# The activations are handed over transposed as well, and the on-chip transposes of them are dropped

**Profiler page.** One profiled execution on the slowest core, in us unless ns is written; L12 is line 12 of the kernel. 1 busy time (PEld: TensorE's weight loads), 2 busy tenths in 40 slices (PEclk: granted clock), 3 DMA queues, 4 the chain that ended last, 5 costly groups with the idle time before them and its releaser, 6 DMA issues.

```text
span 1206.5 us, 19552 instructions
## 1 busy us (share of the span) xinstructions
PE 1183.5 (98%) x6770; PEld 1034.6 (86%) x6770; DVE 905.8 (75%) x2483; ACT 629.6 (52%) x1449; POOL 517.1 (43%) x468
## 2 busy tenths in 40 slices
PE   9999999999999999999999999999999999999997
PEld 8998989898989898988888888988888885578986
DVE  5777777777777777888788977776777689968633
ACT  5555545455445455566454544454454454559663
POOL 3435344435353444366353536353435256210155
PEclk9999999999999999999999999999999999999999
DMA  8343434333343343448352424342433359545672
GB/s 276 78 89 79 90 78 89 83 84 88 73 102 66 81 90 82 109 140 213 71 102 61 101 66 107 73 95 48 101 74 86 60 122 299 199 137 182 193 237 87
DMA packets 250865, 135.53 MB, mean 112 GB/s; under 512 B 191680, under 2 KB 224448, under 8 KB 250768
## 3 DMA queue, kind: packets, MB, share of 16 engines
q1 hardware_dynamic: 244592, 122.50, 41.5%
q10 hardware_dynamic: 5760, 10.49, 2.5%
q0 software_dynamic: 416, 1.31, 0.4%
HBM read 79.20 MB, written 8.91 MB: 73 GB/s over the span
## 4 chain that ended last, share of the span: by engine, by line
PE 79%; DVE 10%; DMA 4%; ACT 3%; POOL 2%; issue 2%; ACTq 0%; POOLq 0%; SPq 0%; DVEq 0%
PE proj L1493 42%; PE y L1493 13%; PE o L1493 9%; PE s L1493 8%; DMA turned<-prob 3%; PE tp L1493 3%; DVE works L2161 1%; PE s L1501 1%; ACT arena L1796 1%; DVE arena L2030 1%; PE o L1501 1%; DVE prob L2079 1%; DVE prob L2081 1%; DVE yacc L2116 1%; PE proj L1501 1%
## 5 line engine op out<-in xcount | busy, mean ns | idle before, releaser
L1493 PE MATMUL proj<-arena 128*128 128x256 f32 (+1 forms) x3504 | 640.3, 333 | 2.0 <-DVE arena L2030 0.8
L1493 PEld LDWEIGHTS proj<-arena 128*128 128x128 f32 x3504 | 532.2, 190 | 63.8 <-DVE arena L2030 4.0
L2393 POOL TENSOR_SCALAR arena<-turned 128x384 fp32r<-128x384 f16 (+1 forms) x256 | 280.0, 1098 | 441.6 <-DMA turned<-prob 386.4
L1796 ACT ACTIVATE arena<-proj 128x256 fp32r<-128x256 f32 (+1 forms) x256 | 124.7, 488 | 192.4 <-PE proj L1493 162.8
L2383 POOL TENSOR_TENSOR arena<-wraw,arena 128x1024 fp32r<-128x1024 f32 x73 | 175.3, 2403 | 108.4 <-ACT arena L1796 108.2
L1493 PE MATMUL y<-arena 128*128 128x512 f32 x816 | 209.9, 393 | 1.3 <-DVE yacc L2116 1.3
L2030 DVE TENSOR_TENSOR arena<-proj,arena 128x512 fp32r<-128x512 f32 (+1 forms) x256 | 140.4, 552 | 77.0 <-ACT arena L1796 75.7
L1853 ACT ACTIVATE arena<-turned 128x384 fp32r<-128x384 f16 (+1 forms) x256 | 126.4, 495 | 115.9 <-DMA turned<-prob 112.6
L1493 PE MATMUL o<-arena 128*128 128x256 f32 (+2 forms) x966 | 171.0, 303 | 5.6 <-POOL arena L2393 3.0
L1493 PEld LDWEIGHTS y<-arena 128*128 128x128 f32 x816 | 148.9, 188 | 30.3 <-DVE yacc L2116 2.8
L1493 PEld LDWEIGHTS o<-arena 128*128 128x128 f32 x966 | 148.7, 189 | 18.7 <-issue 2.2
(11 more groups left out here) (175 smaller groups left out, 981.9 us busy)
## 6 DMA issues: line engine op xcount, KB each, us to landing
wraw<-in_L_attn_Wv SPq DMA_DIRECT2D x16, 512.0 KB, 3.6
wraw<-in_L_attn_Wo SPq DMA_DIRECT2D x16, 512.0 KB, 4.0
wraw<-in_L_attn_Wq SPq DMA_DIRECT2D x15, 512.0 KB, 3.7
wraw<-in_L_attn_Wk SPq DMA_DIRECT2D x15, 512.0 KB, 3.9
turned<-prob SPq DMA_TRANSPOSE x256, 2.8
y_dram<-yacc ACTq DMA_DIRECT2D x16, 256.0 KB, 4.0
out<-works ACTq DMA_DIRECT2D x16, 256.0 KB, 4.2
wraw<-in_L_ffn_wq SPq DMA_DIRECT2D x8, 512.0 KB, 4.8
```

Of the source, the lines that this page charges most:

```text
L1493: ins = e.matmul(out_ap, l[a], r[b], start=first and i == 0 and j == 0, stop=final and i == n - 1 and j == 2, skip_group_check=skip)
L1796: e.activation(dst, src, ACT.Copy).then_inc(*S_.inc(*name, "hi"))
L2393: e.tensor_scalar(strided(pT[1], js[0] * 3 * P + (i - js[0] + 1) * P, 2 * P, n, P), tT[i % 2][:, n:2 * n, :], 1.0 / PROB_SCALE, None, ALU. ...
```

**Old kernel.**

| what | before |
|---|---|
| time, median of 3 (range) | 1208.47 us (1208.13 to 1209.53) |
| profiled execution, its own time / its span | 1208.62 us / 1206.5 us |
| TensorE busy | 1183.5 us, 98% |
| VectorE busy | 905.8 us, 75% |
| ScalarE busy | 629.6 us, 52% |
| GpSimd busy | 517.1 us, 43% |
| DMA | 135.53 MB, mean 112 GB/s |
| chain that ended last | 79% TensorE, 10% VectorE, 4% DMA |

**Reference program.**

```python
def _L0_attn_ref(hidden_states, Wq, Wk, Wv, Wo):
    q = split_heads(hidden_states @ Wq)      # (2, 1024, 512) @ (512, 2048)
    k = split_heads(hidden_states @ Wk)
    v = split_heads(hidden_states @ Wv)
    scores = einsum('bhsd,bhtd->bhst', q, k) * scaling + mask
    out = einsum('bhst,bhtd->bhsd', softmax(scores), v)
    return out.transpose(0, 2, 1, 3).reshape(B, S, 2048) @ Wo
x = _layernorm(x + _L0_attn_ref(x, Wq, Wk, Wv, Wo))
x = _layernorm(x + _L0_ffn_ref(x, ...))
```

**Change tried.** The host hands over, beside x, a copy with dimensions first (`xt`, shape (2, 512, 1024)). It is loaded in pieces of two dim tiles by 512 rows (512 KB), four for each batch, and split straight from SBUF; the transposes are gone. A "turn" now stands for one dim tile of 512 rows and no longer for a row tile, so a product waits for dim tiles, and v waits for all four of its chunk. The first weight pieces are halved by head and no longer by dim tile. The raw rows (for the residual) of batch 0 are loaded after their space has been split. The opening's order is new, the matmuls on ones go from 18, 6, 36 in three places to 40 in one, and JOBS differs in the first 50 to 60 items of each engine and around the handover to batch 1.

```diff
-WARM = (18, 6, 36, 44, 20)
+WARM = (40, 0, 0, 44, 20)
@@ def load_x, turn_x
-        def load_x(b, t):
-            hold(f"work{t % 6}", ("xload", b, t), T_, "turn", b, t, "made")
-            x_loaded[t % 6].plan(b, t)
-            job("xload", b, t)
-
-        def turn_x(b, t, to):
-            hold(to, ("turn", b, t), V_, "turn", b, t, "lo")
+        def load_x(b, p):
+
+            if b == 0:
+                x_first_loaded[p].plan(b, p)
+            else:
+                for slot in (2 * (p % 3), 2 * (p % 3) + 1):
+                    hold(f"work{slot}", ("xload", b, p), V_, "turn", b, 2 * p + 1, "lo")
+                x_loaded[p % 3].plan(b, p)
+            job("xload", b, p)
+
+        def turn_x(b, t):
             job("turn", b, t)
-            bank_of["turn", b, t] = to
@@ the opening
+        load_next(1)
+        load_x(0, 0)
+        load_x(0, 1)
+        load_next(2)
+        load_next()
+        load_x(0, 2)
+        load_x(0, 3)
+        for n in range(FIRSTS):
+            load_half(n, 1)
+        for t in range(TT):
+            load_resid(0, t)
+        job("router")
+
+        job("warm", 0)
+        need("q", 0, 0)
         for t in range(4):
-            load_resid(0, t)
-        load_next(2)
-        for t in range(4, TT):
-            load_resid(0, t)
-        load_next()
-        job("router")
-
-        job("warm", 0)
-        for t, to in enumerate(("tp", "s0", "s1", "o0")):
-            turn_x(0, t, to)
-            if t % 2 == 1:
-                job("warm", 1 + t // 2)
-        need("q", 0, 0)
+            turn_x(0, t)
         need("k", 0, 0)
         put(project_qk(0, "q", 0))
-        for t, to in zip(range(4, TT), ("o1", "y", "tp", "o0")):
-            turn_x(0, t, to)
+        put(project_qk(0, "k", 0, "proj1"))
         lo_engine[0] = lambda n: "G"
         need("v", 0, 0)
-        put(project_qk(0, "k", 0, "proj1"))
+        for t in range(4, TT):
+            turn_x(0, t)
+        for n in range(FIRSTS):
+            job("wfirst", n, 1)
@@ TensorE
-                elif kind == "turn":
-                    b, t = key
...
-                    for k in range(KT):
-                        ins = e.transpose(dst[:, k * P:(k + 1) * P], src[:, k * P:(k + 1) * P], ident[:])
-                    ins.then_inc(*T_.inc("turn", b, t, "made"))
@@ TensorE, qkfirst and qk
-                        pe.wait_ge(*V_.at("turn", b, c * 4 + 3, "lo"))
+                        pe.wait_ge(*split_of_head(which, b, h))
                         pe.wait_ge(*freed(to, "qk", H, which, c))
+                        pe.wait_ge(*V_.at("turn", b, c * KT + 1, "lo"))
                         three_passes(e, bank[to][:, :], pairs[:KT // 2], True, False)
                     else:
-                        pe.wait_ge(*split(which, b, h // HG))
+                        pe.wait_ge(*split_of_head(which, b, h))
+                        pe.wait_ge(*V_.at("turn", b, c * KT + KT - 1, "lo"))
@@ TensorE, v
-                    pe.wait_ge(*V_.at("turn", b, t, "lo"))
+                    pe.wait_ge(*V_.at("turn", b, t // 4 * 4 + 3, "lo"))
@@ ScalarE, high part of x
-                        act.wait_ge(*T_.at("v", NG - 1, TT - 1, "made"))
-                        act.wait_ge(*T_.at("qk", NH - 1, "k" if t < 4 else "q", t // 4, "made"))
-                    src = bank[bank_of["turn", b, t]][:, :].rearrange("p (k n) -> p k n", k=KT)
-                    act.wait_ge(*T_.at("turn", b, t, "made"))
-                    hi_part(xT[0][:, :, t * P:(t + 1) * P], src, "turn", b, t)
+                        act.wait_ge(*T_.at("v", NG - 1, TT - 1 if t >= 4 else 3, "made"))
+                        act.wait_ge(*T_.at("qk", NH - 1, "q", t // 4, "made"))
+                        act.wait_ge(*T_.at("qk", NH - 1, "k", t // 4, "made"))
+                    act.wait_ge(*x_landed(b, t))
+                    hi_part(xT[0][:, t % KT, t // KT * CH:(t // KT + 1) * CH], raw_x(b, t), "turn", b, t)
@@ SyncE
                 elif kind == "xload":
...
+                    src = xt[b, k * P:(k + 2) * P, c * CH:(c + 1) * CH].rearrange("(k p) n -> p k n", p=P)
+                    if b == 0:
+                        e.dma_start(yacc[:, 2 * p:2 * p + 2, :], src).then_inc(x_first_loaded[p].sem, 16)
@@ kernel()
+    arrays["xt"] = np.ascontiguousarray(np.swapaxes(inputs["L0_attn_hidden_states"], 1, 2))
+    args.insert(1, nc.dram_tensor("xt", arrays["xt"].shape, F32, kind="ExternalInput").ap())
```

More of the change, by code:

```diff
@@ L89 @@
[L89 to L98, removed]
@@ L274 @@
-V.qk.19.k.1 T.out.8.4 G.tp.18.6 S.rows.0.0 S.tp.18.6 G.wsplit.41.G V.count.0.0.0 T.scores.19.0 S.o.18.0 V.out.8.4
-T.pv.18.5 S.tp.18.7 V.o.18.0 T.scores.19.1 T.rows.0.1 V.count.0.1.before V.scores.19.0 T.out.8.5 S.rows.0.1
-V.scores.19.1 G.tp.18.7 D.wload.44 S.scores.19.0 V.tie.0.0 S.scores.19.1 V.count.0.1.0 T.pv.18.6 V.norm.19.0 T.pv.18.7
-T.scores.19.2 S.o.18.1 V.out.8.5 D.tp.19.0 T.qkfirst.19.q.1 V.norm.19.1 T.out.8.6 V.scores.19.2 D.tp.19.1 V.o.18.1
-S.scores.19.2 T.qk.19.q.1 G.tp.19.0 V.tie.0.1 S.tp.19.0 V.out.8.6 V.norm.19.2 T.out.8.7 S.qk.19.q.1 S.wsplit.42.G
@@ L294 @@
-S.wsplit.44.G V.v.10.7 T.pv.20.1 G.tp.20.4 V.scores.20.5 T.out.9.1 S.tp.20.4 S.scores.20.5 G.wsplit.44.G V.norm.20.5
-T.scores.20.6 T.rows.0.2 T.qkfirst.21.k.0 S.rows.0.2 V.scores.20.6 D.tp.20.5 V.out.9.1 S.scores.20.6 T.qk.21.k.0
-V.count.0.0.2 D.wload.47 V.norm.20.6 T.out.9.2 S.qk.21.k.0 G.tp.20.5 S.tp.20.5 V.count.0.1.2 D.tp.20.6 V.qk.21.k.0
-T.pv.20.2 V.count.0.2.2 T.pv.20.3 V.out.9.2 T.scores.20.7 V.count.0.3.2 T.scores.21.0 V.count.0.4.before T.out.9.3
-V.count.0.4.2 G.tp.20.6 S.tp.20.6 V.scores.20.7 T.qkfirst.21.k.1 V.scores.21.0 S.scores.20.7 V.out.9.3 S.scores.21.0
@@ L299 @@
-V.norm.20.7 T.qk.21.k.1 V.count.0.5.before D.tp.20.7 T.out.9.4 S.qk.21.k.1 V.norm.21.0 S.wsplit.45.G T.pv.20.4
-V.count.0.5.2 D.tp.21.0 V.qk.21.k.1 G.wsplit.45.G T.scores.21.1 V.out.9.4 S.o.20.0 T.pv.20.5 S.tp.20.7 V.scores.21.1
-T.out.9.5 V.o.20.0 S.scores.21.1 V.tie.0.4 G.tp.20.7 D.wload.48 V.norm.21.1 T.scores.21.2 S.tp.21.0 G.tp.21.0
-T.rows.0.3 T.qkfirst.21.q.1 S.rows.0.3 V.scores.21.2 D.tp.21.1 V.out.9.5 S.scores.21.2 T.qk.21.q.1 V.tie.0.5
-V.norm.21.2 T.out.9.6 S.qk.21.q.1 V.count.0.0.3 D.tp.21.2 S.wsplit.46.G V.count.0.1.3 G.tp.21.1 V.count.0.2.3
@@ L424 @@
-V.lnscore.1.0 V.lnscore.1.1 V.ln.1.2 S.tp.31.3 S.ubias S.ot.0 S.ot.1 S.o.30.1 S.scores.31.6 S.scores.31.7 S.tp.31.4
-S.tp.31.5 S.ot.2 S.ot.3 S.lnorm.1.0 S.lnorm.1.1 S.tp.31.6 S.rows.1.0 S.ot.4 T.rows.1.0 T.pv.31.5 T.p2.0.1 V.out.15.3
-G.tp.31.6 G.tp.31.7 G.ln.1.2 G.ln.1.3 G.ln.1.4 G.ln.1.5 G.ln.1.6 G.wsplit.66.G G.ln.1.7 G.wsplit.67.G G.gather.1
-S.tp.31.7 S.wsplit.67.G S.lnorm.1.2 S.lnorm.1.3 V.ln.1.3 V.ot.4 T.out.15.4 T.pv.31.6 V.count.1.0.0 V.count.1.1.before
-V.tie.1.0 V.count.1.1.0 V.lnscore.1.2 V.out.15.4 V.tie.1.1 S.ot.5 S.ot.6 V.lnscore.1.3 V.ot.5 T.p2half.0.2 T.pv.31.7
@@ L429 @@
-T.rows.1.1 T.out.15.5 T.p2.0.2 T.out.15.6 T.out.15.7 T.p2t.0.0 V.ln.1.4 V.p2r.0.0 V.out.15.5 V.ot.6 V.p2r.0.1
-V.out.15.6 V.ln.1.5 V.ln.1.6 V.out.15.7 V.lnscore.1.4 V.count.1.0.1 V.count.1.1.1 V.count.1.2.before V.count.1.2.1
-V.count.1.3.before V.count.1.3.1 V.lnscore.1.5 V.p2r.0.3 V.as2.0.0 V.wsplit.68.V V.ln.1.7 V.lnscore.1.6 T.p2half.0.3
-T.p2.0.3 T.p2t.0.1 D.tp.31.4 D.tp.31.5 D.hload.2 D.hload.3 D.hload.4 D.hload.5 D.tp.31.6 D.tp.31.7 D.hload.6 D.hload.7
-D.hload.8 D.hload.9 D.hload.10 D.hload.11 D.wload.68 D.hload.12 D.hload.13 D.hload.14 D.hload.15 D.hload.16 D.hload.17
@@ new lines @@
+T.scores.9.3 G.wsplit.22.G S.o.8.1 T.scores.9.4 S.tp.9.1 V.scores.9.3 T.qkfirst.10.q.0 V.o.8.1 S.scores.9.3
+V.scores.9.4 S.tp.9.2 T.qk.10.q.0 G.tp.9.1 D.wload.25 V.norm.9.3 S.scores.9.4 G.tp.9.2 T.out.3.6 V.norm.9.4
+S.qk.10.q.0 D.tp.9.3 T.pv.9.0 V.out.3.6 D.tp.9.4 T.scores.9.5 S.v.5.0 V.qk.10.q.0 T.pv.9.1 T.out.3.7 V.v.5.0
+V.scores.9.5 G.tp.9.3 S.tp.9.3 S.scores.9.5 T.scores.9.6 V.out.3.7 S.wsplit.23.G T.v.5.1 G.tp.9.4 V.scores.9.6
+S.tp.9.4 V.norm.9.5 G.wsplit.23.G S.scores.9.6 T.qkfirst.10.k.0 S.v.5.1 V.v.5.1 D.tp.9.5 V.norm.9.6 T.scores.9.7
@@ new lines @@
+T.scores.12.5 S.qk.13.q.0 V.norm.12.4 D.wload.31 T.pv.12.1 G.tp.12.3 S.tp.12.3 T.out.5.1 V.scores.12.5 D.tp.12.4
+V.qk.13.q.0 S.scores.12.5 T.pv.12.2 V.out.5.1 T.scores.12.6 T.qkfirst.13.k.0 V.norm.12.5 T.out.5.2 V.scores.12.6
+D.tp.12.5 G.tp.12.4 S.tp.12.4 S.scores.12.6 T.scores.12.7 V.norm.12.6 T.pv.12.3 T.qk.13.k.0 V.out.5.2 D.tp.12.6
+G.tp.12.5 S.tp.12.5 V.scores.12.7 T.out.5.3 S.qk.13.k.0 S.scores.12.7 V.qk.13.k.0 T.pv.12.4 V.norm.12.7
+T.qkfirst.13.k.1 G.tp.12.6 S.tp.12.6 V.out.5.3 S.o.12.0 D.tp.12.7 V.o.12.0 T.qk.13.k.1 T.scores.13.0 S.qk.13.k.1
@@ new lines @@
+T.scores.15.0 T.pv.14.2 S.turn.1.0 S.turn.1.1 S.scores.14.7 S.scores.15.0 S.wsplit.33.G S.tp.14.5 S.tp.14.6
+S.qk.15.k.1 V.norm.14.6 V.norm.14.7 V.scores.15.0 T.qkfirst.15.k.1 T.qk.15.k.1 T.out.6.3 G.wsplit.32.G G.wsplit.33.G
+G.tp.14.7 G.tp.15.0 T.scores.15.1 V.out.6.2 V.out.6.3 T.pv.14.3 T.pv.14.4 V.norm.15.0 V.scores.15.1 T.out.6.4
```

(98 more changed lines are left out.)

784 lines of the change are left out of this document (370 added, 414 removed).

**Outcome.** The edit cost 0.97% of the run time.

The changed kernel took 1220.29 us (median of 4 runs, 1219.88 to 1222.62), the kernel before 1209.0 us (4 runs): a ratio of 1.0097, 95% interval 1.0085 to 1.0109. It is about 11.7 us slower, where 6.5 us less was forecast.

A forecast was written before the change was run, and what follows sets the result against it. The prediction took TensorE to bound the kernel before and after; 3.5 + 1.7 + 2.3 = 7.5 us off, about 1 us given back, so 6.5 us less: 1202.0 us, with 1198.5 to 1205.3 us holding it 8 times in 10.

The forecast's parts named there:

- what leaves TensorE's queue reaches the end: Whole kernel: TensorE bounds it before and after, so each microsecond removed shortens it unless a data wait replaces it.
- eight groups of transposes less in batch 1: Batch 1: eight groups of four transposes removed from TensorE, at most 0.44 us each, 3.5 us off.
- the opening gains 1.7 + 2.3 us and gives back about 1: Batch 0: four transpose groups removed, 1.7 us; first projection 2.3 us earlier; waits give back about 1 us.
- the whole 1 us that was set aside: Opening: about 1 us given back, for waiting on x's second piece (0.5 to 1 us) and possibly slow first matmuls.
- the strongest way to a loss: First 45 us or handover: late ScalarE or transfer idles TensorE 8 us or more, 1209 to 1212 us; slower: 0.02.
- The sum itself, 6.5 us: Whole kernel: 3.5 + 1.7 + 2.3 = 7.5 us off, about 1 us given back, so 6.5 us: 1202.0 us.

**Why the prediction was wrong.**

The main cause: dropping 52 matmuls (each with a weight load) from TensorE's program ahead of the steady part moved every later 16 KB fetch of TensorE's instructions by some 5 to 12 us of work. In the new places fetches fell onto DMA transposes of the attention probabilities that had little slack, the six that were read landed 1.0 to 1.8 us later than before, and TensorE waited 20.6 us from 45 to 1000 us and not 9.3. The number that shows it: the changed kernel with 92 matmuls on ones in place of 40 took 1204.1 us (the kernel before, in the same batch, 1210.2), and with 168, one fetch's worth more than 40, 1221.3 us (the kernel before: 1208.8), with the same order of work and first projections equally fast. At most 5.9 of these 17 us are the 76 matmuls themselves. The waits from 45 to 1000 us are 10.3 us with 92 and 20.8 us with 168. With the 40 kept and 104 waits on a count long reached added behind them (52 instructions, no work for the array) the fetches moved back by part of the way, and the kernel took 1214.2 us, though its first projection started at 9.53 us and not at 8.35.

- Forecast: what leaves TensorE's queue reaches the end, unless a wait for data takes its place. This is the step that failed. I looked for such waits only where the order of work was rewritten. TensorE had been busy 493.32 of 495.00 us from 45 to 540 us, and I read that as a bound by TensorE alone; it also meant an order in which no transfer happened to be late. The margin was small: a transpose that landed 1.5 us later stopped TensorE for 1.3 us.
- Forecast: eight groups of transposes less in batch 1, 3.5 us. With only this part of the change (the old opening, batch 1 split straight from the transposed copy) the kernel took 1204.49 us beside 1210.21, a ratio of 0.9956, 5.3 us (3.6 to 6.9). The mechanism is right. In its trace 2.8 us are gained by the 57th addition of an out-projection, just past the handover, and 6.8 us by the last, so part of the gain comes from later stretches that the forecast did not name.
- Forecast: the opening gains 1.7 + 2.3 us and gives back about 1. The first projection was expected at 7.3 to 7.8 us and started at 8.35 us, since the first piece of x was split only from 5.66 us, not 5. TensorE had idled 2.58 us, and its 24 first matmuls took 7.36 us, where they took 5.74 us once 92 matmuls on ones kept it busy: the slow clock alone cost 1.6 us, more than the whole 1 us that was set aside. Granted clock in the two openings: 0.94 and 0.86 for 0 to 10 and 10 to 18 us with 40, 1.00 and 1.00 with 92.
- Forecast: the strongest way to a loss is a late transfer or ScalarE in the first 45 us or at the handover, 1209 to 1212 us. TensorE had no idle time from 18 to 45 us after the change, and the new handover alone was a gain. The new waits came at 67, 133, 202 and 319 us and from 600 to 920 us (from 600 to 1000 us TensorE waited 10.0 us and not 4.3). Putting the transfers of 45 to 70 us back in the old order changed nothing (1220.78 us).
- The sum itself, 6.5 us, is near what the change gives once the fetches are back in their old places and the clock is kept up: with 92 matmuls on ones the kernel took 1204.09 us beside 1210.21, 6.1 us less. That closeness is in part luck. With the new handover alone it was already 5.7 us less (1204.49), so the new opening, forecast at 3 us, adds 0.4 us to the medians, which is within their noise; its first addition of an out-projection comes 1.6 us earlier than before.

In the traces the changed kernel and the one with 92 are 14.9 us apart in span (1217.6 and 1202.7). 10.3 us are waits from 45 to 1000 us, 1.6 us the slow clock of the opening, and 1.7 us the slow clock from 70 to 80 us (10 us at 0.83), which follows the idle 1.9 us ahead of 69.34 us. The rest, 1.3 us, was not followed.

What stays open: six waits of the changed kernel (at 133, 202, 651, 701, 765 and 834 us, 5.9 us together) come after a transpose that landed late beside a packet of q8, the queue that fetches instructions. The same six transposes landed in time in the kernel before and in the changed kernel with 92 matmuls on ones, where no packet fell beside them. Only the first of the six waits was followed back link by link. The wait at 319 us has no packet beside the transpose ahead of it, which landed after 4.3 us there and after 4.6 us in the kernel before, so its cause is not known, and the rest of the 11.3 us of new waits is tied to the fetches only by the comparison of the kernels with 92 and 168 matmuls on ones and with 104 waits, that is by the number of instructions ahead. Nor are fetches more often in flight with a transpose in every slow kernel: a packet of q8 was running 1.0 to 2.5 us after the issue in 33 of 256 transposes after the change, 31 with 92, 24 with 168 and 24 before. What differs is which transposes they meet. Over the changed kernel these 33 landed after 3.8 us on average, the other 223 after 3.0. Why a transpose lands 1.5 us late beside a packet that takes 0.9 to 1.4 us is open too.
